# A four-layer graph network on one core: scores collected only while counting, and the later layers cut into groups of row tiles

## The chip, the cores and the metric

The kernel runs on one core of a Trainium2 chip. The metric is the time of one execution in microseconds (us) on the device. Before the change the median of three runs is 1893.42 us (1892.62 to 1893.54). Five engines work side by side, each through its own list of instructions in order: PE (matrix products), DVE (elementwise and reductions), ACT (functions and copies), POOL (here the indirect gathers) and SP (other transfers). They wait for one another by semaphores.

## What is computed

1875 nodes with 256 features, 60000 edges (sorted by destination), and four layers one after another, each followed by adding its result to x and normalising every row:

```python
edge_index = jnp.stack([src, dst])
x = _layernorm(x + _L0_gnn_ref(x, ...), axis=-1)   # attention over edges with 8 edge types, 4 heads
x = _layernorm(x + _L1_gnn_ref(x, ...), axis=-1)   # messages by 2 edge types, summed, then gates and a small network
x = _layernorm(x + _L2_gnn_ref(x, edge_index, ...), axis=-1)   # two convolutions over neighbours
x = _layernorm(x + _L3_gnn_ref(x, edge_index, ...), axis=-1)   # one attention over the heads of a few edges
```

In the first layer every edge has a score per head, `leaky_relu(el + er)`, with `el` from its source and `er` from its destination; a softmax over the edges of each destination weighs the source's transformed row, and the weighted rows are summed by destination. In the second and third layer messages are summed by destination as well, there as a product of a matrix of edge counts (the adjacency) with the messages of all nodes. A convolution of the third layer projects the rows, sums them over neighbours, divides by the count, multiplies by two matrices and divides each row by its length.

## The kernel before

Edges are taken in 469 tiles of 128. Nodes stand in 15 row tiles (`NT`) of 128 rows, 256 columns each. The program goes through these stages:

1. **Tables** (to about 155 us): PE multiplies the nodes by the weights of the eight edge types; the products go to a table in memory with the scores beside each row.
2. **The er stage** (155 to 329): 32 groups of PE products (L1503, L1505, L1517) spread out the destinations' scores. In each, PE broadcasts keys into banks, ACT copies half of them out (L580, L582) and clears a piece of the adjacency (`zero`, L568), DVE turns them into one-hots (L994, L998), and PE selects. Five further products (L1544) end it.
3. **Counting** (329 to 809): 586 steps. In each DVE makes two one-hots (L1037, L1038), PE multiplies them (L1554), ACT copies the counts out of the bank (`a_evac`, L605), and DVE adds them into the adjacency (L1044). One-hots are made eight steps ahead; PE has four banks. DVE's loop is turned every 32 steps.
4. **Softmax** (to 919), **weighted sum** by destination (L1612, to 1157), and then the second, third and fourth layer.

**The gather.** Beside stages 2 and 3 POOL gathers the source row of every edge (L523), one indirect transfer for each of the 469 tiles, in 67 batches (`NGB`) of seven (`GB`). There are three buffers (`NSLOT`). SP stores each batch (`rows_b`), and ACT's `collect(b)` (L561) copies its scores away. Before batch b, POOL waits until batch b - 3 is stored and collected:

```python
if b >= NSLOT:
    pool.wait_ge(r_st[k], 16 * (b // NSLOT))
    pool.wait_ge(s["collected"], b - NSLOT + 1)
```

A collect waits for its batch and stands in ACT's list between other work, so whatever is behind it on ACT waits too. Where collects stand is set by a table of three numbers, `GC_ER, GC_ET, GC_LOOP = 10, 2, 62`: ten in the er stage behind every third group, two among the five products that end it, and the others spread over 576 steps of counting, one after every 11 or 12 evacuations, so that 62 are done by the end of the loop. The last five follow behind the loop. The softmax's scans of the first three quarters need the collects up to 55, those of the last quarter all 67.

**The later layers.** `layer_norm` on DVE works on all 15 row tiles: statistics (L1181), mean and variance (L1184), the root on ACT (`ln_sqrt`), reciprocal, then normalising (L1190). Then PE transposes (`transpose_x`, L1624) all of it in four groups (`GROUPS`: tiles 0 to 3, 4 to 7, 8 to 11, 12 to 14) into the eight banks, ACT and DVE copy one half each (`xt_evac`), and PE waits for all eight copies before it goes on. `bias_parts` splits biases into three terms, seven linked DVE operations. In the second layer `hidden` (L1641) and products (L1657) run, then the aggregation (L1673), then gates (L1693) and the small network in five column blocks. In the third layer each of two rounds projects 15 tiles (L1731), ACT casts the first part of each message (L654) and DVE makes the remainders (`rest`, L1226 to L1228); the aggregation follows, then the output tiles (L1742 to L1745, two banks each), which DVE scales, adds and squares (L1302 to L1304). Only behind the last tile come the root and the division, in the second round also the addition to x (L1317). SP loads the weights of the third layer when the last product of the second is done (L442), the fourth's (L447) when the second round's tiles are done. The fourth layer's products (L1756) are copied out by ACT (L740).

`link` makes DVE wait for its own last result. `large`, a flag that PE computes from the edges (L1617), chooses between two forms of the messages on three engines; here it is 0.

## Time and profile before

| | us |
|---|---|
| median of three runs | 1893.42 |
| profiled execution | 1887.77 |
| its span, first to last instruction | 1886.0 |
| PE busy | 1449.4 (77%) |
| DVE busy | 1150.9 (61%) |
| ACT busy | 761.6 (40%) |
| POOL busy | 540.3 (29%) |
| granted PE clock, mean | 0.763 |

All the trace's times come from the one profiled execution, which is 5.65 us below the median; its own time is 1.77 us more than its span. Busy shares are averages over stages with different limits, so what a stage waits for has to be read from its own rows: a row in order of time has the start, the length, the engine, the line, what it writes and reads, and in brackets how long the engine stood idle before it and what ended that.

### The profile page before, as it was taken

What the parts mean: (1) busy time and instruction counts of PE and PEld (TensorE: products, weight loads), DVE (VectorE), ACT (ScalarE), POOL (GpSimd) and SP (SyncE); (2) the same over time, 40 slices, a digit from 0 to 9 for tenths busy, and PEclk for the clock granted to TensorE, in tenths of its full rate; (3) what the DMA queues carried; (4) which work ended last, traced back from release to release, by engine and by line L of the source; (5) the groups of instructions that cost most, each with busy time, mean ns of one, the idle gap of its engine ahead of it and who ended that gap; (6) DMA issues with size and microseconds to landing.
All of it is one profiled execution on the core that took longest, in us unless ns stands there. A gap on an engine that the chain in (4) does not pass through costs nothing.

```text
span 1886.0 us, 22094 instructions
## 1 busy us (share of the span) xinstructions
PE 1449.4 (77%) x5398; PEld 742.8 (39%) x5398; DVE 1150.9 (61%) x2998; ACT 761.6 (40%) x1163; POOL 540.3 (29%) x517
## 2 busy tenths in 40 slices
PE   5897999777777665511799996989999699999740
PEld 3344654111111111111587775544445444644530
DVE  6314554999999988827899887520912620620627
ACT  1333543777777655510100000357753266056022
POOL 0104555577777777770000000000000000000024
PEclk9997557555555556555699998989999899999875
DMA  4534544455555555562488882000000100000023
GB/s 154 163 136 155 167 144 156 152 182 185 193 189 179 190 195 193 189 194 87 163 293 274 272 265 70 1 25 1 0 1 1 34 0 2 1 1 1 12 56 73
DMA packets 74860, 223.92 MB, mean 119 GB/s; under 512 B 17384, under 2 KB 26516, under 8 KB 74260
## 3 DMA queue, kind: packets, MB, share of 16 engines
q1 hardware_dynamic: 50804, 158.00, 23.8%
q0 software_dynamic: 23968, 64.77, 12.7%
q8 instruction: 53, 0.87, 0.2%
q14 instruction: 35, 0.29, 0.0%
HBM read 140.09 MB, written 82.63 MB: 118 GB/s over the span
## 4 chain that ended last, share of the span: by engine, by line
PE 56%; DVE 16%; POOL 13%; issue 10%; DMA 2%; ACT 2%; DVEq 1%; SPq 0%; POOLq 0%; ACTq 0%
PE bank L1673 16%; POOL arena L523 12%; PE bank L1612 12%; PE bank L1476 5%; PE bank L1517 4%; PE bank L1503 3%; PE bank L1693 2%; PE bank L1745 2%; DVE arena L1037 2%; PE bank L1657 2%; DVE arena L1079 2%; PE bank L1742 2%; DVE arena L1038 1%; DVE adjacency L1044 1%; PE bank L1641 1%
## 5 line engine op out<-in xcount | busy, mean ns | idle before, releaser
L523 POOL DMA_INDIRECT arena<-feat_table,arena x469 | 503.3, 1073 | 290.2 <-issue 235.9
L1554 PE MATMUL bank<-arena 128*128 128x480 f16 x586 | 322.5, 565 | 153.1 <-DVE arena L1038 109.2
L605 ACT ACTIVATE arena<-bank 128x480 uint16<-128x480 f32 x586 | 314.3, 582 | 92.0 <-PE bank L1554 89.5
L1673 PE MATMUL bank<-arena 128*128 128x472 f16 x1440 | 294.9, 369 | 12.0 <-DVE arena L1228 8.1
L531 POOL DMA_INDIRECT arena<-al_table,edge_ends x15 | 14.6, 971 | 977.7 <-DMA al_table<-arena 973.5
L1044 DVE TENSOR_TENSOR adjacency<-adjacency,arena 128x480 uint16 x586 | 232.3, 396 | 19.0 <-ACT arena L605 11.7
L1612 PE MATMUL bank<-arena 128*128 x966 | 229.4, 393 | 0.8 <-issue 0.3
L1554 PEld LDWEIGHTS bank<-arena 128*128 128x128 f16 x586 | 60.6, 103 | 415.3 <-DVE arena L1038 311.5
L1673 PEld LDWEIGHTS bank<-arena 128*128 128x128 bf16 x1440 | 142.7, 99 | 164.4 <-issue 18.4
L1038 DVE TENSOR_SCALAR arena<-iota,arena 128x480 f16<-128x480 f16 x586 | 198.1, 338 | 0.0
L1612 PEld LDWEIGHTS bank<-arena 128*128 128x128 f32 x966 | 175.4, 191 | 55.1 <-issue 33.2
L1135 DVE TENSOR_TENSOR arena<-arena 128x1024 f32<-128x1024 f32 x118 | 139.9, 1212 | 13.1 <-DMA arena<-edge_rows 11.1
L1037 DVE TENSOR_SCALAR arena<-iota,arena 128x128 f16<-128x128 f16 x586 | 142.4, 243 | 0.4 <-ACT adjacency L568 0.4
L715 ACT ACTIVATE arena<-adjacency 128x1888 f16<-128x1888 uint16 x30 | 108.8, 3628 | 50.2 <-PE bank L1673 50.2
L676 ACT ACTIVATE arena<-adjacency 128x1888 f16<-128x1888 uint16 x30 | 109.0, 3637 | 34.5 <-PE bank L1673 34.5
L1476 PE MATMUL bank<-arena 128*128 128x512 f32 x240 | 111.1, 618 | 5.9 <-ACT arena L554 3.0
L637 ACT ACTIVATE ln_rstd<-ln_mean_var 128x15 f32<-128x15 f32 x3 | 0.6, 215 | 264.8 <-DVE ln_mean_var L1186 264.8
L1249 DVE COPY arena<-bank 128x472 f32<-128x472 f32 x12 | 6.9, 641 | 149.6 <-PE bank L1673 149.6
L1142 DVE TENSOR_TENSOR arena<-iota,arena 128x1024 f32<-128x1024 f16 (+1 forms) x61 | 73.7, 1209 | 9.8 <-PE bank L1612 9.5
L1517 PE MATMUL bank<-arena 128*128 x588 | 73.3, 188 | 7.8 <-issue 4.1
L554 ACT ACTIVATE arena<-bank 128x512 f32<-128x512 f32 x60 | 35.8, 597 | 100.4 <-PE bank L1476 96.7
L1517 PEld LDWEIGHTS bank<-arena 128*128 128x128 f16 x588 | 58.7, 105 | 37.8 <-issue 25.0
(291 smaller groups left out, 1525.2 us busy)
## 6 DMA issues: line engine op xcount, KB each, us to landing
edge_rows<-arena SPq DMA_DIRECT2D x67, 910.0 KB, 4.1
arena<-edge_rows SPq DMA_DIRECT2D x117, 520.0 KB, 4.5
feat_table<-arena SPq DMA_DIRECT2D x60, 260.0 KB, 2.1
arena<-feat_table,arena POOLq DMA_INDIRECT x469
arena<-in_w SPq DMA_DIRECT2D x1, 2048.0 KB, 9.7
arena<-in_xT SPq DMA_DIRECT2D x1, 1920.0 KB, 18.3
arena<-in_x SPq DMA_DIRECT2D x1, 1792.0 KB
xt_table<-arena SPq DMA_DIRECT2D x3, 528.0 KB, 3.0
```

Of the source, the lines that this page charges most:

```text
L523: g.indirect_dma_start(out=SLOT[k][:, j, :], out_offset=None, in_=feat_t, in_offset=bass.IndirectOffsetOnAxis(ap=IE[:, GB * b + j:GB * b + ...
L605: a.activation(EV[st % AS].rearrange("p r k -> p (r k)"), PS[4 + st % 4][:, 0:R2 * KW], ACT.Copy)\
L676: a.activation(chunk(CH1, c % 2, wide), ADJ[:, r, :].rearrange("p (n s) -> p n s", s=SH)[:, :, sh], ACT.Copy).then_inc(s["chunk_ready"], 1)
L1037: v.tensor_scalar(OHS[st % AS], iota128[:, :], lo, None, ALU.is_equal)
L1038: v.tensor_scalar(OHK[st % AS], iota480[:, :], key, None, ALU.is_equal).then_inc(s["a_oh"], 1)
L1044: v.tensor_tensor(dst, dst, EV[st % AS], ALU.add).then_inc(s["a_add"], 1)
L1135: v.tensor_tensor(rows, rows, al, ALU.mult).then_inc(s["r_wgt"], 1)
L1476: ins = mm(PS[c][:, :], XT0[:, k, P * t:P * (t + 1)], W0[:, k, 512 * c:512 * (c + 1)], start=(k == 0), stop=(k == 1))
L1517: ins = mm(PS[4 + g % 2][:, 3 * H * k:3 * H * (k + 1)], KO[g % 3][:, lo:lo + P], ERW[:, bass.ds(offs[k], 3 * H)], start=True, stop=True)
L1554: mm(PS[4 + st % 4][:, 0:R2 * KW], OHS[st % AS], OHK[st % AS], start=True, stop=True).then_inc(s["a_mm"], 1)
L1612: mm(BANKS[:, bass.ds(out_at, D)], OHR[:, (st // RG) % ORING, P * (st % RG):P * (st % RG + 1)], FBf[:, bass.ds(places[st % RK] >> 12, D)], ...
L1673: ins = mm(PS[4 * fo + j][:, 0:CW], m[:, P * fo:P * (fo + 1)], ch[:, CW * j:CW * (j + 1)], start=(c == 0 and q == 0), stop=(c == n - 1 and ...
```

## The change

**Collects.** `GC_ER` and `GC_ET` are gone, and with them all collects of the er stage; `GC_LOOP` is 65, counted from 0, so that one stands behind every 8 or 9 evacuations. POOL's list is the same; with three batches gathered it waits for the first collect, which now stands in the counting stage.

**The flag.** The product behind `large` and its copy move from behind the weighted sum to ahead of the er stage; ACT, DVE and PE read it before the later layers.

**The second layer's start.** DVE adds, takes statistics and variances, and normalises by groups of row tiles; PE's transposes are cut by group, with `hidden(0)` and `hidden(1)` between them; the biases are split while the weighted sum ends.

**The third layer's start.** The four biases are loaded behind the second layer's aggregation and split in the second column block; the counts' products (the divisors) move behind the first gate products; in the last block 12 of 15 row tiles are normalised before the last product; the first two chunks of the adjacency are cast by ACT in blocks 2 and 3; PE's transposes go to four banks in turn, and the projection waits for the weights alone.

**Between the rounds, and the fourth layer.** The output tiles take one bank each. DVE takes root, division and, in the second round, addition to x, statistics and normalising group by group behind its tiles; PE's transposes stand among the tiles, and the next products start with the first group. The fourth layer's weights are loaded after the first round, and their columns for the scores (`attention_columns`) are made under the second round's aggregation.

The core of the diff:

```diff
-GC_ER, GC_ET, GC_LOOP = 10, 2, 62
+GC_LOOP = 65
...
+        def xt_bank(n, q):
+
+            return 2 * q if n < 2 else 4 + 2 * (q % 2)
...
+            sp.wait_ge(s["chunk_used"], R2 * SH)
+            for i, b in enumerate((bp1, bl1, bp2, bl2)):
+                sp.dma_start(BROW[1][0:3, D * i:D * (i + 1)], b.broadcast_to([3, D])).then_inc(s["ld_b2"], 16)
             sp.wait_ge(s["x3_mm"], NC)
             for i, w in enumerate((wp1, wl1, wr1, wp2, wl2, wr2)):
                 sp.dma_start(W2L[i], w.rearrange("(k p) n -> p k n", k=2)).then_inc(s["ld_wt2"], 16)
-            for i, b in enumerate((bp1, bl1, bp2, bl2)):
-                sp.dma_start(BROW[0:3, D * i:D * (i + 1)], b.broadcast_to([3, D])).then_inc(s["ld_wt2"], 16)
-
-            sp.wait_ge(s["o_mm"], 2 * NT)
+
+            sp.wait_ge(s["o_mm"], NT)
...
-                if g % 3 == 0 and g:
-                    collect(g // 3 - 1)
...
-                if c % 2:
-                    collect(GC_ER + c // 2)
...
-            got = GC_ER + GC_ET
+            got = 0
             for n in range(A_N):
                 for u in range(AU):
                     a_evac(n, AS + u)
-                    due = GC_ER + GC_ET + (GC_LOOP - GC_ER - GC_ET) * (AU * n + u + 1) // (A_N * AU)
+                    due = GC_LOOP * (AU * n + u + 1) // (A_N * AU)
...
+                if c in (2, 3):
+                    act.wait_ge(s["bias_ready"], 2)
+                    early_cast(0, c - 2)
+                if c == NC - 1:
+                    ln_sqrt(5, 0, NT - 3)
...
+                for q, (t0, t1) in enumerate(GROUPS):
+                    act.wait_ge(s["o_ready"], NT * v + t1)
+                    a.activation(RS[:, t0:t1], RS[:, t0:t1], ACT.Sqrt).then_inc(s["nrm_done"], 1)
+                    if v == 0 and q:
+                        xt_evac(2, q - 1)
+                    if v == 1:
+                        ln_sqrt(7 + q, t0, t1)
+                    if v == 1 and q >= 2:
+                        xt_evac(3, q - 2)
+                if v == 0:
+                    xt_evac(2, 3)
+            xt_evac(3, 2)
+            xt_evac(3, 3)
...
+            dve.wait_ge(s["big_mm"], 1)
+            v.tensor_copy(FLG[:, 0:1], PS[6][:, 0:1]).then_inc(s["flag_ready"], 1)
...
+            def stats(t0, t1):
+                for t in range(t0, t1):
+                    ins = v.bn_stats(ST[:, t, :], X[:, t, :])
+                return ins
+
+            def variance(t0, t1):
+                for t in range(t0, t1):
                     ins = v.bn_aggr(MV[:, t, :], ST[:, t, :])
                 link(ins)
-                v.tensor_scalar(MV[:, :, 1], MV[:, :, 1], EPS, None, ALU.add).then_inc(s["var_ready"], 1)
-                dve.wait_ge(s["std_ready"], lns[0])
-                link(v.reciprocal(RS[:, :], RS[:, :]))
-                for t in range(NT):
+                v.tensor_scalar(MV[:, t0:t1, 1], MV[:, t0:t1, 1], EPS, None, ALU.add).then_inc(s["var_ready"], 1)
...
+            def normalise(n, t0, t1):
+                dve.wait_ge(s["std_ready"], n)
+                link(v.reciprocal(RS[:, t0:t1], RS[:, t0:t1]))
+                for t in range(t0, t1):
...
+            bias_parts(3, 0)
...
+            for q, (t0, t1) in enumerate(GROUPS):
+                for k in (2 * q, 2 * q + 1):
+                    n = min(2, NT - 2 * k)
+                    xv = X[:, 2 * k:2 * k + n, :].rearrange("p t d -> p (t d)")
+                    v.tensor_tensor(xv, xv, PS[k][:, 0:n * D], ALU.add).then_inc(s["ht_add"], 1)
+                dve.wait_ge(s["ht_add"], 2 * (q + 1))
+                link(stats(t0, t1))
+                variance(t0, t1)
+                if q:
+                    normalise(q, *GROUPS[q - 1])
+                if q >= 2:
+                    xt_evac(0, q - 2)
+            normalise(4, *GROUPS[3])
+            xt_evac(0, 2)
+            xt_evac(0, 3)
...
+                if c == 1:
+                    dve.wait_ge(s["ld_b2"], 64)
+                    bias_parts(4, 1)
+                if c == NC - 1:
+                    variance(0, NT - 3)
+                    normalise(5, 0, NT - 3)
...
+            xt_evac(1, 0)
+            xt_evac(1, 1)
+            normalise(6, NT - 3, NT)
+            xt_evac(1, 2)
+            xt_evac(1, 3)
...
+                    for t in range(t0, t1):
+                        dve.wait_ge(s["o_mm"], NT * u + t + 1)
+                        link(v.tensor_scalar(B1[:, t, :], PS[t % 4][:, 0:D], RC[:, t:t + 1], None, ALU.mult))
+                        link(v.tensor_tensor(B1[:, t, :], B1[:, t, :], PS[t % 4][:, D:2 * D], ALU.add))
+                        v.tensor_tensor_reduce(out=REM, in0=B1[:, t, :], in1=B1[:, t, :], scale=1.0, scalar=0.0,
+                                               op0=ALU.mult, op1=ALU.add, accum_out=RS[:, t:t + 1]).then_inc(s["o_ready"], 1)
+                    if u == 1 and q:
+                        normalise(6 + q, *GROUPS[q - 1])
+                    dve.wait_ge(s["nrm_done"], 4 * u + q + 1)
+                    link(v.tensor_scalar(RS[:, t0:t1], RS[:, t0:t1], 1e-12, None, ALU.max))
+                    link(v.reciprocal(RS[:, t0:t1], RS[:, t0:t1]))
+                    for t in range(t0, t1):
+                        if u == 0:
+                            ins = v.tensor_scalar(B1[:, t, :], B1[:, t, :], RS[:, t:t + 1], 0.0, ALU.mult, ALU.max)
+                        else:
+                            ins = v.scalar_tensor_tensor(X[:, t, :], B1[:, t, :], RS[:, t:t + 1], X[:, t, :], ALU.mult, ALU.add)
+                    if u == 0:
+                        ins.then_inc(s["h_ready"], 1)
+                        if q:
+                            xt_evac(2, q - 1)
                     else:
                         link(ins)
-            xt_evac(3)
+                        link(stats(t0, t1))
+                        variance(t0, t1)
+                        if q >= 2:
+                            xt_evac(3, q - 2)
+                if u == 0:
+                    xt_evac(2, 3)
+            normalise(10, *GROUPS[3])
+            xt_evac(3, 2)
+            xt_evac(3, 3)
...
+            pe.wait_ge(s["flag_cmp"], 2)
+            mm(PS[6][:, 0:1], ones[:, :], FLF[:, 2:3], start=True, stop=True).then_inc(s["big_mm"], 1)
...
+            pe.wait_ge(s["ld_wt1"], 16 * 5)
+            pe.wait_ge(s["bias_ready"], 1)
+            transpose_x(0, 0, X, s["ln_done"], 0)
+            transpose_x(0, 1, X, s["ln_done"], 0)
+            xt_ready(0, 0)
             hidden(0)
-            pe.wait_ge(s["bias_ready"], 1)
+            transpose_x(0, 2, X, s["ln_done"], 0)
+            xt_ready(0, 1)
+            hidden(1)
+            transpose_x(0, 3, X, s["ln_done"], 0)
+            xt_ready(0, 3)
...
+            pe.wait_ge(s["cnt_red"], 1)
+            for t in range(NT):
+                w = min(P, NW - P * t)
+                ins = mm(PS[7][0:w, t:t + 1], CNTS[:, P * t:P * t + w], ones[:, 0:1], start=True, stop=True)
+            ins.then_inc(s["cnt_mm"], 1)
...
+            pe.wait_ge(s["ld_wt2"], 96)
             pe.wait_ge(s["bias_ready"], 2)
+            for t in range(4):
+                project(0, t)
             for u in range(2):
-                Wp, Wl, Wr = W2L[3 * u:3 * u + 3]
-                for t in range(NT):
-                    if t >= 4:
-                        pe.wait_ge(s["p_ev"], NT * u + t - 3)
-                    mm(PS[t % 4][:, 0:D], ones16[0:3, :], BP[0:3, 2 * u, :], start=True, stop=False)
-                    for k in range(2):
-                        ins = mm(PS[t % 4][:, 0:D], XT[:, k, P * t:P * (t + 1)], Wp[:, k, :], start=False, stop=(k == 1))
-                    ins.then_inc(s["p_mm"], 1)
+                Wl, Wr = W2L[3 * u + 1:3 * u + 3]
+                for t in range(4, NT):
...
+                    if u == 0 and t in (7, 11):
+                        transpose_x(2, t // 4 - 1, B1, s["h_ready"], 0)
+                    if u == 1 and t == 11:
+                        transpose_x(3, 0, X, s["ln_done"], 8)
                 if u == 0:
-                    transpose_x(2, B1, s["h_ready"], 0)
-            transpose_x(3, X, s["ln_done"], 8)
-
+                    transpose_x(2, 2, B1, s["h_ready"], 0)
+                    pe.wait_ge(s["o_ready"], NT)
+                    for t in range(4):
+                        project(1, t)
+                    transpose_x(2, 3, B1, s["h_ready"], 0)
+            transpose_x(3, 1, X, s["ln_done"], 8)
+            transpose_x(3, 2, X, s["ln_done"], 8)
+            pe.wait_ge(s["o_ready"], 2 * NT)
             pe.wait_ge(s["vl3_done"], 1)
-            for t in range(NT):
-                if t >= 4:
-                    pe.wait_ge(s["t_ev"], t - 3)
-                for k in range(2):
-                    ins = mm(PS[t % 4][:, 0:D + 2 * H], XT[:, k, P * t:P * (t + 1)], WT3[:, k, :], start=(k == 0), stop=(k == 1))
-                ins.then_inc(s["t_mm"], 1)
+            for t in range(4):
+                attend(t)
```

How the order moves, at three places. First ACT's list where the er stage ends and counting begins, before (L568 clears, L594 copies a product of the er stage out, L561 is a collect, L605 an evacuation of counting):

```order
L568 ACTIVATE adjacency<-ones 128x1158
L561 ACTIVATE arena<-arena 128x28
L594 ACTIVATE arena<-bank 74x512
L568 ACTIVATE adjacency<-ones 128x1160
L605 ACTIVATE arena<-bank 128x480 x20
L561 ACTIVATE arena<-arena 128x28
L605 ACTIVATE arena<-bank 128x480 x12
```

and now (L573, L597, L566 and L606 are the same four):

```order
L573 ACTIVATE adjacency<-ones 128x1158
L597 ACTIVATE arena<-bank 74x512
L573 ACTIVATE adjacency<-ones 128x1160
L606 ACTIVATE arena<-bank 128x480 x17
L566 ACTIVATE arena<-arena 128x28
L606 ACTIVATE arena<-bank 128x480 x9
```

The collects ahead of counting are gone; the first stands behind 17 evacuations, the next ones behind 8 or 9 each, where before it was 20 and then 11 or 12.

Second, PE's list from the end of the weighted sum into the second layer, before (L1617 is the flag's product, L1624 the transposes, L1641 `hidden`, L1655 and L1657 the message products):

```order
L1612 MATMUL bank<-arena 128x256
L1617 MATMUL bank<-unsorted_count,ones 128x1
L1624 MATMUL bank<-ident,arena 128x128 x30
L1633 TENSOR_LOAD unsorted_flag
L1633 ISA x2
L1641 MATMUL bank<-arena 128x384 x8
L1655 MATMUL bank<-arena,ones 128x256
L1657 MATMUL bank<-arena 128x256 x2
```

and now (L1673 transposes, L1686 `hidden`, L1709 and L1711 message products):

```order
L1664 MATMUL bank<-arena 128x256
L1673 MATMUL bank<-ident,arena 128x128 x16
L1686 MATMUL bank<-arena 128x384 x4
L1673 MATMUL bank<-ident,arena 128x128 x8
L1686 MATMUL bank<-arena 128x384 x4
L1673 MATMUL bank<-ident,arena 128x128 x6
L1709 MATMUL bank<-arena,ones 128x256
L1711 MATMUL bank<-arena 128x256 x2
```

The transposes, 30 in a row before, stand in pieces of 16, 8 and 6, with a hidden product behind each of the first two.

Third, the end of PE's list, before (L1743 and L1745 belong to the last output tile, L1756 are the fourth layer's products):

```order
L1743 MATMUL bank<-arena,ones 128x256
L1745 MATMUL bank<-arena 128x256 x2
L1624 MATMUL bank<-ident,arena 128x128 x30
L1756 MATMUL bank<-arena 128x264 x30
L155 UNCONDITIONAL_BRANCH
```

and now (L1816 is the end of the last output tile, L1673 transposes, L1793 the fourth layer's products):

```order
L1816 MATMUL bank<-arena 128x256 x2
L1673 MATMUL bank<-ident,arena 128x128 x16
L1793 MATMUL bank<-arena 128x264 x8
L1673 MATMUL bank<-ident,arena 128x128 x6
L1793 MATMUL bank<-arena 128x264 x22
L155 UNCONDITIONAL_BRANCH
```

Eight transposes now stand three tiles ahead of this piece, 16 behind the last tile, and the last six behind the first four tiles of the fourth layer's products (two instructions each).

## Rows read from the trace of the kernel before

**Rows 1.** The page's costliest groups: line, operation, count, busy, mean ns, idle before.

```profile
L523 POOL DMA_INDIRECT arena<-feat_table,arena x469 | 503.3, 1073 | 290.2 <-issue 235.9
```

**Rows 2.** POOL in order of time: start, length (us), engine, line, operation, [idle before].

```profile
341.15 0.94 POOL L523 DMA_INDIRECT arena<-feat_table,arena  x1 [10.56 <-ACT arena L561]
405.74 1.17 POOL L523 DMA_INDIRECT arena<-feat_table,arena  x1 [0.30 <-ACT arena L561]
407.21 0.95 POOL L523 DMA_INDIRECT arena<-feat_table,arena  x1 [0.30 <-issue]
798.41 0.95 POOL L523 DMA_INDIRECT arena<-feat_table,arena  x1 [0.30 <-issue]
851.78 0.94 POOL L523 DMA_INDIRECT arena<-feat_table,arena  x1 [0.30 <-issue]
```

**Rows 3.** ACT in order of time, the last collect.

```profile
854.75 0.23 ACT L561 ACTIVATE arena<-arena 128x28 f32<-128x28 f32 x1 [8.65 <-DMA arena<-feat_table,arena]
```

**Rows 4.** Groups of instructions by line in 345 to 560, counting: count, busy, idle before.

```profile
L523 POOL DMA_INDIRECT arena<-feat_table,arena x151 | 168.4, 1115 | 46.8 <-issue 43.4 <-ACT arena L561 3.4
L1044 DVE TENSOR_TENSOR adjacency<-adjacency,arena 128x480 uint16 x267 | 105.6, 395 | 2.9 <-DVE arena L1057 2.9
```

**Rows 5.** DVE in order of time, the turn of its counting loop.

```profile
407.63 0.20 DVE L1057 COPY arena<-arena 128x64 f32 x1 [1.13 <-issue]
```

**Rows 6.** DVE in order of time, the scans of the first three quarters.

```profile
812.56 6.90 DVE L1079 TENSOR_TENSOR_SCAN arena<-arena 128x384 f32<-128x384 f32 x8
```

**Rows 7.** Busy us of each engine (with counts), clock, DMA: the er stage.

```profile
163.60:307.20 143.60, 135.04 (x792) 81.45 (x792) 77.67 (x133) 66.73 (x125) 84.49 (x87) 0.51 0.50 159
```

**Rows 8.** PE in order of time: the selections of four groups of the er stage.

```profile
168.19 2.58 PE L1517 MATMUL bank<-arena 128*128 x20 [0.30 <-issue]
201.28 2.61 PE L1517 MATMUL bank<-arena 128*128 x20
216.02 2.20 PE L1517 MATMUL bank<-arena 128*128 x20
246.69 2.32 PE L1517 MATMUL bank<-arena 128*128 x20
```

**Rows 9.** DVE and PE in order of time, into the second layer.

```profile
1156.61 4.60 DVE L1162 TENSOR_TENSOR arena<-arena,bank 128x512 f32<-128x512 f32 x8 [8.82 <-PE bank L1612]
1161.27 0.59 PE L1617 MATMUL bank<-unsorted_count,ones 128*128 128x1 f32 x2 [4.70 <-DVE arena L1162]
1184.91 0.28 PE L1655 MATMUL bank<-arena,ones 3*128 3x256 bf16 x1
```

**Rows 10.** PE and DVE in order of time, into the third layer.

```profile
1490.69 3.43 PE L1719 MATMUL bank<-ones,arena 128*128 128x1 f32 x30 [0.70 <-ACT arena L644]
1500.49 0.42 DVE L1226 SCALAR_TENSOR_TENSOR arena<-bank,arena 128x256 f32<-128x256 f32 x1 [2.28 <-ACT arena L654]
1522.96 0.43 DVE L1228 TENSOR_TENSOR arena<-arena 128x256 bf16<-128x256 f32 x1
```

**Rows 11.** Busy us of each engine, clock, DMA share, GB/s: 1486 to 1488.

```profile
1486.00:1488.00 2.00, 2.00 (x11) 2.00 (x10) 2.00 (x7) 0.89 (x2) 0.00 (x0) 0.50 0.09 31
```

**Rows 12.** PE and DVE in order of time, between the two convolutions.

```profile
1633.58 1.13 PE L1745 MATMUL bank<-arena 128*128 128x256 f32 x4
1645.81 0.42 DVE L1226 SCALAR_TENSOR_TENSOR arena<-bank,arena 128x256 f32<-128x256 f32 x1 [1.93 <-ACT arena L654]
```

**Rows 13.** DVE and ACT in order of time, into the fourth layer.

```profile
1780.09 0.48 DVE L1302 TENSOR_SCALAR arena<-bank,recip_count 128x256 f32<-128x256 f32 x1 [0.73 <-PE bank L1745]
1782.27 6.03 DVE L1317 SCALAR_TENSOR_TENSOR arena<-arena,ln_rstd 128x256 f32<-128x256 f32 x15
1788.34 5.00 DVE L1181 BATCH_NORM_STATS2 ln_stats<-arena 128x6 f32<-128x256 f32 x15
1795.25 4.93 DVE L1190 TENSOR_SCALAR arena<-arena,ln_mean_var,ln_rstd 128x256 f32<-128x256 f32 x15
1821.34 0.39 ACT L740 ACTIVATE arena<-bank 128x264 f32<-128x264 f32 x1 [0.50 <-PE bank L1756]
```

More of the change, by code:

```diff
@@ L706, in _ @@
                 a.activation(X2, PS[7][:, 0:CN], ACT.Relu, bias=BC[:, 19:20]).then_inc(s["x2_ev"], 1)
[L707 to L708 removed]
+            ln_sqrt(6, NT - 3, NT)
+            for q in range(4):
+                xt_evac(1, q)
             for v in range(2):
                 def messages2(wide):
[L712 to L716 removed]
                     for t in range(NT):
```

268 lines of the change are left out of this document (121 added, 147 removed).

## Prediction, made before the changed kernel ran

> **What bounds the kernel now.** I read the page first. PE has the largest busy share, but the costliest line is POOL's gather, 469 instructions, 503 us busy [rows 1]. A share does not say who waits, so I went to the instructions in order of time. POOL takes up again at 341.15 after standing 10.56 us for ACT's collect. From there to the gather at 798.41 lie 323 intervals, 1.416 us each, and 40 more reach the last gather at 851.78 [rows 2]. So 364 of the 469 gathers are issued in the counting stage and 105 before it, in the er stage. Between the 364 POOL has nothing but its own 0.30 of issue: it is the bound of this half. ACT says the same from the other side: its last collect, at 854.75, stood 8.65 us for gathered rows [rows 3], and the softmax cannot start its last quarter before that collect. After 852 POOL is off the path, and PE and DVE alternate through the layers, with gaps at each change of layer.
>
> **The gather.** The change takes the 12 collects out of the er stage, and POOL may be only three batches of seven ahead of them. So 21 gathers run in the er stage in place of 105, and 448 remain for counting. What does one cost there? In 345 to 560, where collects keep no one waiting, 151 gathers fit into 215 us, 1.424 each, and DVE makes 267 steps, 0.805 each [rows 4]. Two neighbours show what sets the price: the gather at 405.74 takes 1.17 plus 0.30, 1.47 in all, while DVE runs its one-hots; the one at 407.21 takes 0.95 plus 0.30, 1.25 [rows 2], and in just that stretch DVE stands at the head of its turn [rows 5].
>
> The new pace asks for a collect every 576/65 = 8.86 steps, 7.13 us of DVE's work, while seven gathers take 9.97. So from about the sixth batch on ACT stands at each collect, its evacuations queue behind, PE's four banks fill, and DVE stands too. While DVE stands, POOL runs at 1.25, about 15% cheaper. With T for the time of a batch, T = 9.97 - 0.15 (T - 7.13), so T = 9.6 and a gather takes 1.37. The start: the first collect stands behind 17 evacuations where the next one stood behind 20, 2.4 us earlier; the er stage gives 5 back and a flag takes 0.9 (both below). POOL restarts at 341.15 - 2.4 - 5 + 0.9 = 334.65, the last gather comes 447 x 1.37 = 612.4 later, at 947, **95.3 us after** 851.78. What follows it is the same chain: two batches, some 18 us, lie behind the last collect of the loop, and the scans of the first three quarters, 6.9 us [rows 6], fit into them.
>
> Bounds: 1.25 for every gather gives 42 us, 1.47 for every one 140.
>
> **The er stage, with POOL standing.** PE is busy 135.0 of 143.6 us at the lower clock, DVE 77.7, ACT 66.7 [rows 7]. A collect is a short copy on an ACT that is half idle; removing it frees nothing by itself. But PE's groups are shorter where POOL stands part of the time: seven groups from 168.19 to 201.28 take 4.73 each with POOL issuing without a pause, seven from 216.02 to 246.69 take 4.38 [rows 8]. What is idle on PE, 8.6 us, is about the most that can come back, and the first groups still run beside the 21 gathers. I take 5 of 0 to 9. The Trainium skill, "SBUF — State Buffer", section "SBUF: two separate sides", says that PE and ACT have ports of their own and wait for no one; by it the er term would be 0 and the whole 1965. The rows differ with POOL's work, so I keep 5 but let 0 into the range. The test for repeated edges (a matmul, a copy on DVE) now stands ahead of the er weights, on the path to the er stage: the matmul takes 0.59 [rows 9], with copy and hand-over 0.9.
>
> **Into the second layer.** DVE's work stays: 8 adds, 4.6 us [rows 9], and per tile 0.33 of statistics and 0.33 of normalising, as in [rows 13]. Cut in four groups, transposes and the first two hidden products run between. Following the order: a group is two adds (1.15), four statistics (1.3), variances (0.5), and then the group before it is normalised (1.6). The first group is ready 7.7 us after the adds begin, the second at 12.3; the first hidden block runs 13.7 to 16.6, the second 18.3 to 21.1, the last transposes and copies end at 22.7. The first message product starts at 1156.61 + 22.9 = 1179.5 in place of 1184.91 [rows 9]: **5.4 gained**. The bias split (seven short operations, 5.5 us) moves into DVE's wait for the last placements, 8.8 us; without that wait it would be back on the path.
>
> **Into the third layer.** Twelve tiles are normalised while DVE waits for the last product; the second bias split (6.9 us) runs in DVE's wait for a product, the first two chunk casts (3.6 each) in ACT's; without those waits they would cost what they take. Projection then starts when the weights are in, and their traffic is as good as over from 1486 [rows 11]. DVE's first remainder moves from 1500.49 to 1489.3, and the fifteen no longer have the hole behind ACT's casts: 21 us in place of 22.9 up to 1523.4 [rows 10], 13.1 gained. Against it the counts, 3.43 us of PE [rows 10], move from behind the bias split to between the first two gate products, where PE is the path. **9.7** net.
>
> **Between the two convolutions.** PE is busy to 1634.7, and DVE's remainders begin at 1645.81 [rows 12]. Now 16 transposes (2.8 us) run inside the output tiles, so PE ends 2.8 later; then eight transposes, four projections (5.1) and only then the last six transposes, whose copies ACT and DVE must make before the first message. The remainders begin at about 1646.4, later by 0.6, and a hole of 2.3 behind the casts is gone. **1.5 gained**; this edit mostly gives back what it takes.
>
> **Into the fourth layer.** Before, adds, statistics and normalising (6.0, 5.0, 4.9 us) stand one after another behind the last output tile; that tile and its norm take 2.18 from 1780.09 to 1782.27, 1.41 and 0.77 [rows 13]. Now they run group by group, and DVE becomes the bound: 15 x 1.41 + 4 x 0.8 = 24.4 for the tiles, 6.0, 5.0, 1.9 for variances, 6.1 with four reciprocals, 2.4 for four copies, 45.8 in all from 1748 on, with waits 1797; the attention columns go into DVE's idle time under the aggregation. The last transposes end at 1798.4, ACT's first copy of the layer's output is out at 1799.3 and eleven behind the fourth, at 0.89, end at 1809.6, in place of 1821.7 [rows 13]: **12 gained**.
>
> Sum: 95.3 - 5.4 - 9.7 - 1.5 - 12.0 = **+66.7**. The profiled execution took 1887.77 us and goes to 1954.5; the median of the runs is 5.65 higher, so 1893.42 + 66.7 = **1960**.
>
> **Rivals.**
> A, the gathers are as cheap as POOL alone can make them: ACT's stalls let POOL run at 1.25 throughout. For it: the gather at 407.21. Against: DVE still works some 70% of each batch. 447 x 0.12 = 54 less: 1906. Chance 0.07.
> B, every gather in counting is locked out, 1.47 throughout: 447 x 0.10 = 45 more, 2005. Even unstalled counting shows 1.424, so I give it 0.05. The Trainium skill, same page and section, would have it so: while DVE runs an operation that uses both its ports, POOL cannot write descriptors. By that rule moving gathers from the er stage to under the one-hots is the wrong way; the two gathers above agree with it, but for DVE's pauses.
> C, the groups gain nothing: small pieces leave PE cold, and each hand-over costs what it hides. For it: the first products after each gap take longer. 1960 + 28.6 = 1989. Chance 0.06.
> D, the other side: in the er stage PE is granted the upper clock once POOL stands. Then DVE's 77.7 us of work bound the 143.6, counting and POOL begin up to 61 us earlier than I have it, and the gather costs 34. With the groups at their best (38) that is 1889; it is faster than before from about 67 us of er time on, or less with better groups. Against: PE runs at the lower clock there while it is busy nearly without a gap, and nothing ties that to POOL. Chance 0.03.
>
> **How the numbers follow.** The forecast has 0.79. Its own range: gathers at 1.32 to 1.42 (22 either way), er stage 0 to 9 (+5, -4), layers 18 to 38 (+11, -9): about 1932 to 1990. To hold 8 in 10 I stretch it to **1926 to 1996**, which takes in C and leaves out A, B and D. A change of 0.2%, 3.8 us, is what a measurement can tell. Only D, and the far end of A with the best of the groups, come there: faster 0.03, same 0.02, slower 0.95.
>
> **What would show it.** POOL stands from about 184 to 335 after 21 gathers, then issues without a wait to about 947, at 1.37. ACT's idle time before collects grows to well over 200 us; counting ends some 20 us before the gather. The third layer's remainders begin some 11 us sooner behind the last product, the fourth layer's copies end 12 sooner behind the aggregation. Wrong if the last gather lies before 900, or if the layers after it are not 18 to 38 us shorter.

## The result, and the profile after

| | before, us | changed, us |
|---|---|---|
| median | 1893.02 (8 runs, 1886.47 to 1894.63) | 1957.18 (8 runs, 1950.81 to 1960.37) |
| profiled execution | 1887.77 | 1946.02 |
| span | 1886.0 | 1944.3 |
| PE, DVE, ACT, POOL busy | 1449.4, 1150.9, 761.6, 540.3 | 1400.4, 1157.0, 732.0, 540.5 |
| granted PE clock, mean | 0.763 | 0.773 |

The changed kernel takes 1.0336 times as long, 95% interval 1.0317 to 1.0354: 64.2 us by the medians, where 66.7 was summed. The profiled execution of the changed kernel lies 11 us below its median, that of the kernel before 5.3, so the two traces show less of it: 58.3 us of span.

The page of the changed kernel, its costliest groups (columns as in [rows 1]; L528 is the gather, L566 a collect, L1068 DVE's add):

```profile
L528 POOL DMA_INDIRECT arena<-feat_table,arena x469 | 503.4, 1073 | 386.4 <-issue 239.2
...
L1068 DVE TENSOR_TENSOR adjacency<-adjacency,arena 128x480 uint16 x586 | 234.2, 400 | 148.5 <-ACT arena L606 142.3
...
L566 ACT ACTIVATE arena<-arena 128x28 f32<-128x28 f32 x67 | 15.1, 225 | 323.4 <-DMA arena<-feat_table,arena 323.4
```

POOL's work is the same to 0.1 us; its idle time has grown from 290.2 [rows 1] to 386.4, by 96. ACT stands 323.4 us at collects, and DVE 142.3 for the evacuations behind them. POOL in order of time (columns as in [rows 2]) shows where:

```profile
155.70 1.01 POOL L528 DMA_INDIRECT arena<-feat_table,arena  x1 [97.51 <-issue]
...
181.64 0.95 POOL L528 DMA_INDIRECT arena<-feat_table,arena  x1 [0.30 <-issue]
329.15 0.94 POOL L528 DMA_INDIRECT arena<-feat_table,arena  x1 [146.57 <-ACT arena L566]
...
387.88 1.16 POOL L528 DMA_INDIRECT arena<-feat_table,arena  x1 [0.30 <-issue]
389.35 0.95 POOL L528 DMA_INDIRECT arena<-feat_table,arena  x1 [0.30 <-issue]
...
947.05 0.95 POOL L528 DMA_INDIRECT arena<-feat_table,arena  x1 [0.30 <-issue]
```

POOL issues 21 gathers, stands 146.57 us for the first collect, and then 447 intervals of 1.382 us, a mix of long and short gathers as in the two lines from 387.88 on, lead without a pause to 947.05, 95.3 later than the 851.78 of [rows 2].

Behind the gather, five lines of DVE and ACT mark the borders of the layers (first add into the second layer, last product added there, first remainder of the third, ACT's last copy of the fourth) and one PE's first message product:

```profile
1252.06 1.28 DVE L1233 TENSOR_TENSOR arena<-arena,bank 128x512 f32<-128x512 f32 x2 [3.25 <-PE bank L1664]
1275.53 0.26 PE L1709 MATMUL bank<-arena,ones 3*128 3x256 bf16 x1 [1.29 <-ACT arena L668]
1575.07 0.69 DVE L1309 TENSOR_TENSOR arena<-arena,bank 128x512 f32<-128x512 f32 x1 [3.67 <-PE bank L1772]
1584.29 0.42 DVE L1251 SCALAR_TENSOR_TENSOR arena<-bank,arena 128x256 f32<-128x256 f32 x1 [2.42 <-ACT arena L658]
1720.32 0.42 DVE L1251 SCALAR_TENSOR_TENSOR arena<-bank,arena 128x256 f32<-128x256 f32 x1
1879.28 0.39 ACT L762 ACTIVATE arena<-bank 128x264 f32<-128x264 f32 x1 [0.50 <-PE bank L1793]
```

From the first add to the end it was 1886.0 - 1156.61 = 729.4 [rows 9]; now it is 1944.3 - 1252.06 = 692.2, 37 us shorter in these two executions.

### The profile page after: what moved, and what is told of

The parts are those of the page before. It is cut to its first block, busy times and chain, and to the rows that moved or that the text cites. A ratio compares the mean times of both kernels' runs of the same rounds, so it can differ in the third digit from the quotient of the medians.

```text
span 1944.3 us, 22161 instructions
## 1 busy us (share of the span) xinstructions
PE 1400.4 (72%) x5398; PEld 734.8 (38%) x5398; DVE 1157.0 (60%) x3024; ACT 732.0 (38%) x1176; POOL 540.5 (28%) x517
## 4 chain that ended last, share of the span: by engine, by line
PE 52%; POOL 24%; DVE 11%; issue 9%; DMA 2%; ACT 1%; SPq 0%; DVEq 0%; POOLq 0%; ACTq 0%
POOL arena L528 24%; PE bank L1727 15%; PE bank L1664 11%; PE bank L1523 5%; PE bank L1566 3%; PE bank L1552 3%; PE bank L1747 2%; PE bank L1711 2%; DVE arena L1103 2%; PE bank L1686 1%; PE bank L1816 1%; PE bank L1593 1%; DMA arena<-in_xT 1%; PE bank L1813 1%; PE bank L1793 1%
## 5 line engine op out<-in xcount | busy, mean ns | idle before, releaser
L528 POOL DMA_INDIRECT arena<-feat_table,arena x469 | 503.4, 1073 | 386.4 <-issue 239.2
L1603 PE MATMUL bank<-arena 128*128 128x480 f16 x586 | 287.0, 553 | 318.1 <-ACT arena L606 269.2
L1068 DVE TENSOR_TENSOR adjacency<-adjacency,arena 128x480 uint16 x586 | 234.2, 400 | 148.5 <-ACT arena L606 142.3
L606 ACT ACTIVATE arena<-bank 128x480 uint16<-128x480 f32 x586 | 282.9, 594 | 19.4 <-PE bank L1603 19.0
L1603 PEld LDWEIGHTS bank<-arena 128*128 128x128 f16 x586 | 60.6, 103 | 544.7 <-issue 337.2
L566 ACT ACTIVATE arena<-arena 128x28 f32<-128x28 f32 x67 | 15.1, 225 | 323.4 <-DMA arena<-feat_table,arena 323.4
L1566 PE MATMUL bank<-arena 128*128 x588 | 71.9, 189 | 3.0 <-issue 2.2
```

The lines of the kernel that those rows point to most:

```text
L528: g.indirect_dma_start(out=SLOT[k][:, j, :], out_offset=None, in_=feat_t, in_offset=bass.IndirectOffsetOnAxis(ap=IE[:, GB * b + j:GB * b + ...
L606: a.activation(EV[st % AS].rearrange("p r k -> p (r k)"), PS[4 + st % 4][:, 0:R2 * KW], ACT.Copy)\
L1068: v.tensor_tensor(dst, dst, EV[st % AS], ALU.add).then_inc(s["a_add"], 1)
L1566: ins = mm(PS[4 + g % 2][:, 3 * H * k:3 * H * (k + 1)], KO[g % 3][:, lo:lo + P], ERW[:, bass.ds(offs[k], 3 * H)], start=True, stop=True)
L1603: mm(PS[4 + st % 4][:, 0:R2 * KW], OHS[st % AS], OHK[st % AS], start=True, stop=True).then_inc(s["a_mm"], 1)
```

## The experiments

Medians are given with the ratio to the kernel before on the same chip and its 95% interval. Its median there was 1893.2, 1892.8 and 1892.8 in the three groups of runs (the first four experiments, the next four, the last two).

### The two halves apart

First the groups alone (the changed kernel with the collects as they were):

```diff
-GC_LOOP = 65
+GC_ER, GC_ET, GC_LOOP = 10, 2, 62
...
+                if g % 3 == 0 and g:
+                    collect(g // 3 - 1)
...
+                if c % 2:
+                    collect(GC_ER + c // 2)
```

> The changed kernel with the collects of the kernel before put back (10 in the er stage, 2 among the products that end it, 62 by the end of counting): the groups and the moved flag alone. Theory (the two halves of the change add up; the gather's loss is the collects' alone and the layers gain what the two traces show, 37 us): last gather at 850 to 853 as before, median 1893 - 37 = 1856, between 1850 and 1862. Rival 1 (the layers gain only because they come 95 us later or on a chip rested by PE's idle counting stage): 1880 to 1893. Rival 2 (the gains are only the 28.6 that the prediction summed): 1864.

Measured: 1862.47, ratio 0.9844 (0.9827 to 0.986), last gather at 854.61, 1.6 later than expected. That is 30.7 us less, nearer to the 28.6 of the prediction than to the 37 of the two traces, so the theory's 37 fails and rival 1 is out.

Then the collects alone (the kernel before without its 12 early collects, 65 in counting):

```diff
-GC_ER, GC_ET, GC_LOOP = 10, 2, 62
+GC_ER, GC_ET, GC_LOOP = 0, 0, 65
...
-                if g % 3 == 0 and g:
-                    collect(g // 3 - 1)
...
-                if c % 2:
-                    collect(GC_ER + c // 2)
```

> The kernel before with the collects alone moved: none in the er stage, 65 spread over counting, later layers as before. Theory (additive): 21 gathers in the er stage, the last gather at 945 to 949, the er stage 8 us shorter all the same, layers as before, median 1893 + 95 = 1988, between 1980 and 1996. Rival (the shorter er stage comes from the moved flag or from the groups): er stage as long as before, last gather some 8 us later, median about 1996 or above.

Measured: 1985.15, ratio 1.0487 (1.0468 to 1.0507), 92 us more; last gather at 941.09, 4 sooner than expected. The er stage runs from PE's first selection to DVE's first add of counting. In the kernel before that is from 168.19 [rows 8] to the first of these lines, in the changed kernel from the second to the third:

```profile
330.12 0.41 DVE L1044 TENSOR_TENSOR adjacency<-adjacency,arena 128x480 uint16 x1 [2.02 <-ACT arena L605]
...
166.12 0.94 PE L1566 MATMUL bank<-arena 128*128 x7 [0.28 <-issue]
320.34 0.41 DVE L1068 TENSOR_TENSOR adjacency<-adjacency,arena 128x480 uint16 x1 [2.35 <-ACT arena L606]
```

It takes 154.7 us with the collects alone, as in the changed kernel (154.2), against 161.9 before and 160.8 with the groups alone: so what goes with the collects shortens it, and the flag and the groups have at most 1 us of it. The halves add up to within 3 us: 92.0 - 30.7 = 61.3, and 64.2 was measured for both.

### Fewer collects in counting, and more in the er stage

The change leaves open whether ACT's 323 us at the collects are a cost or a shadow. The changed kernel with 48 collects in counting:

```diff
-GC_LOOP = 65
+GC_LOOP = 48
```

> The changed kernel with 48 collects in place of 65 spread over counting, one behind every 12 evacuations, the last 19 behind the loop; still none in the er stage. Theory (POOL is the bound, ACT's standing at the collects is only its shadow): DVE runs nearly unstalled at 0.81 per step, counting ends near 810 to 830 in place of 932, and yet the time is no better: gathers cost 1.41 to 1.42 in place of 1.38, the last one comes at 955 to 975, median 1962 to 1985. Rival (the loss is ACT standing at collects that come too early): with the standing gone some 90 us come back, median about 1870.

Measured: 1957.81, ratio 1.0347 (1.0327 to 1.0367), the same as the changed kernel. The rival is out; the theory holds, though time and last gather lie a little under its ranges. DVE and POOL of this run in order of time:

```profile
788.36 0.41 DVE L1068 TENSOR_TENSOR adjacency<-adjacency,arena 128x480 uint16 x1 [0.26 <-DVE adjacency L1068]
```

```profile
787.87 1.05 POOL L528 DMA_INDIRECT arena<-feat_table,arena  x1 [0.30 <-issue]
789.23 0.95 POOL L528 DMA_INDIRECT arena<-feat_table,arena  x1 [0.30 <-issue]
...
953.78 0.94 POOL L528 DMA_INDIRECT arena<-feat_table,arena  x1 [0.30 <-issue]
```

Counting ends at 788.8, 143 us before it does in the changed kernel (931.6), and not one of them is seen at the end: POOL goes on to 953.78. Where an engine stands tells nothing of the end when another one is the bound. Counting ended earlier than expected, since ACT hardly stood (44.7 us up to 785).

Five collects put back into the er stage, as a dose between none and ten:

```diff
-GC_LOOP = 65
+GC_ER, GC_LOOP = 5, 65
...
+                if g % 6 == 0 and g:
+                    collect(g // 6 - 1)
```

> The changed kernel with five collects put back into the er stage, behind every sixth group, and the other 60 of 65 spread over counting. If every collect there lets POOL issue seven more gathers ahead of counting, and a gather in counting costs 1.38: 56 gathers in the er stage, 35 x 1.38 = 48 us less, some 3 given back by a longer er stage, last gather near 902 in place of 947, median 1957 - 45 = 1912 (1904 to 1920): about halfway. Rival (the first few collects give nothing, since counting has room for the rest, or all is given back): 1945 or more.

Measured: 1913.9, ratio 1.0119 (1.0082 to 1.0155), last gather at 907.78: 43 us of median back for 35 gathers, 39 of it at the last gather.

And more than before, one behind every second group, two among the products, 47 spread over counting:

```diff
-GC_LOOP = 65
+GC_ER, GC_ET, GC_LOOP = 15, 2, 64
...
+                if g % 2 == 0 and g:
+                    collect(g // 2 - 1)
```

> The changed kernel with more collects in the er stage than before, not fewer: one behind every second group from the third on (15), 2 among the products that end it, the other 47 of 64 spread over counting. If what counts is how many gathers are issued before counting: POOL issues without a pause to the 126th gather (18 batches) at about 320 to 325, the other 343 take 1.42 each, the last gather comes near 808 (800 to 820), 45 us before the 852 of the kernel before; the er stage is up to 6 us longer; with the layers' 37: median 1893 - 45 - 37 = 1811, between 1803 and 1830. Rival (a collect in the er stage holds up ACT, and PE behind it, so that the er stage grows by as much as POOL gains): er stage over 20 us longer, median 1840 or more.

Measured: 1815.34, ratio 0.9585 (0.9568 to 0.9602). Groups of this run by line (count, busy, mean ns, idle before), first POOL in the er stage, 160 to 310, then in counting, 345 to 560, then the last gather:

```profile
L528 POOL DMA_INDIRECT arena<-feat_table,arena x119 | 115.0, 966 | 36.3 <-issue 36.0 <-ACT arena L566 0.3
```

```profile
L528 POOL DMA_INDIRECT arena<-feat_table,arena x150 | 170.3, 1135 | 45.7 <-issue 42.7 <-ACT arena L566 3.0
```

```profile
808.42 0.95 POOL L528 DMA_INDIRECT arena<-feat_table,arena  x1 [0.30 <-issue]
```

POOL hardly stands from its first gather to its last, and a gather in the er stage costs 0.97 + 0.30 against 1.13 + 0.30 in counting: early gathers are cheaper too. This kernel beats both, by 78 and 142 us. The four kernels lie nearly on a line: 21, 56, 105 and 137 gathers begun ahead of the first add of counting (the expectation had counted 126 for the last) end the gather at 947.05, 907.78, 851.78 and 808.42, 1.1, 1.1 and 1.4 us sooner per gather (in the last step POOL's standing of 10.56 ahead of counting [rows 2] goes as well).

### What lengthens the er stage

In the four kernels it takes 154.2, 158.3, 161.9 and 164.5 us, some 0.1 more per gather, yet collects go with gathers. So the last kernel again, with the copies left out of the early collects:

```diff
+                if b < GC_ER:
+                    act.sem_inc(s["collected"], 1)
+                    return
```

> The kernel with early collects (e3_early), whose 15 collects in the er stage wait and release POOL, but leave out the copy itself (the scores of these batches are zero, so the first layer is not the right one). From the first selection of the er stage to the first add of counting it took 164.5 us in e3_early, 154.2 in the changed kernel, which has 21 gathers and no collect there. If the gathers lengthen the er stage: 162 to 165 still. If ACT's copies do (15 x 0.23 = 3.5 us of ACT, each in front of what PE waits for): 161 or less, down to 155 if nothing else does.

Measured: 164.0 (one run, 1816.02). The copies do not lengthen it. Nor does ACT's waiting at the early collects: in 160 to 310 of the kernel with early collects it does not stand at one of the 15.

```profile
L566 ACT ACTIVATE arena<-arena 128x28 f32<-128x28 f32 x15 | 3.5, 231 | 0.0
```

What is left goes with the gathers, be it POOL's work or the transfers, which were not told apart. PE's selections by line in 164 to 302 of the kernel with early collects, and in 164 to 293 of the changed kernel:

```profile
L1570 PE MATMUL bank<-arena 128*128 x572 | 70.8, 189 | 7.9 <-DVE arena L1022 3.7 <-DVE arena L1026 2.1 <-issue 1.4
```

```profile
L1566 PE MATMUL bank<-arena 128*128 x572 | 69.8, 189 | 1.5 <-issue 0.7
```

The selections themselves take 189 ns in both; PE waits more for DVE's comparisons, whose means differ by 12 ns at most. What delays them was not tried; it stays open.

### What makes a gather 1.17 us

The prediction had put the longer gathers down to DVE's one-hots. Two runs leave out one kind of DVE's work each:

```diff
-                    onehots(AS + u, SK[:, 0, u:u + 1], SK[:, 1, u:u + 1])
+                    v.memset(OHK[(AS + u) % AS][:, 0:2], 0.0).then_inc(s["a_oh"], 1)
```

> The changed kernel with DVE's one-hots of counting left out from the ninth step on (a 2-column memset stands in their place, PE multiplies the first eight steps' one-hots again and again, so the adjacency is not the right one); the adds, the evacuations, the collects and the gathers stay. It asks what makes a gather 1.17 us long rather than 0.95. If it is DVE's one-hots: nearly all gathers at 0.95 + 0.30, the last one at 329 + 447 x 1.25 = 888, time 59 us under the changed kernel's, about 1898. If it is DVE's adds, or any work of DVE: gathers at 1.13 or more in two of three, last gather 930 to 947, time 1940 to 1957.

```diff
-                v.tensor_tensor(dst, dst, EV[st % AS], ALU.add).then_inc(s["a_add"], 1)
+                v.memset(EV[st % AS][:, 0, 0:2], 0).then_inc(s["a_add"], 1)
```

> The opposite of e6_onehots: the changed kernel with DVE's adds into the adjacency left out (a 2-column memset in their place, so the adjacency stays empty), one-hots kept. If the one-hots lengthen the gathers: more than half of them still 1.17, last gather 935 to 947, time about 1945 to 1957. If the adds do: all at 0.95, last gather 888, about 1898.

Measured: 1928.1 without one-hots (ratio 1.0198, 1.0171 to 1.0225), 1900.74 without adds (1.0052, 1.0036 to 1.0068); last gathers at 920.54 and 899.73, where 947.05 had been. The gathers in 345 to 560, by line: in the changed kernel, without one-hots, without adds:

```profile
L528 POOL DMA_INDIRECT arena<-feat_table,arena x156 | 168.7, 1081 | 47.5 <-issue 47.2 <-ACT arena L566 0.3
```

```profile
L528 POOL DMA_INDIRECT arena<-feat_table,arena x164 | 165.3, 1008 | 50.0 <-issue 50.0
```

```profile
L528 POOL DMA_INDIRECT arena<-feat_table,arena x169 | 163.5, 967 | 51.5 <-issue 51.5
```

Over the 0.95 of an undisturbed gather it is 131 ns with both, 58 with the adds alone, 17 with the one-hots alone. Neither theory holds in its pure form: neither kind alone makes the whole, and the adds weigh more. The Trainium skill, "SBUF — State Buffer", section "SBUF: two separate sides", counts besides the operations that use both ports also those with two inputs in SBUF, as the adds have, among those that keep out a POOL operation that reads SBUF, and says that the loser is blocked for the whole instruction. That the adds matter agrees. Of DMAs that POOL issues, though, the same section reports that copies in the two-port mode stalled them and `tensor_tensor`, the form of these adds, did not; here the adds lengthened the gathers most, and the measurement decides. The size settles nothing about a full block: an add takes 0.40 us, so a wait for the end of one that is running would lie between 0 and 0.40, and the gathers beside unbroken DVE work were 0.22 longer.

### Two places in the later layers

The kernel with early collects, with the counts' products moved into PE's hole in the last column block of the second layer:

```diff
             gates(0)
-            pe.wait_ge(s["cnt_red"], 1)
...
                 if c + 1 < NC:
                     gates(c + 1)
+                else:
+                    pe.wait_ge(s["cnt_red"], 1)
+                    pe.wait_ge(s["gate_ev"], 6 * c + 1)
...
+                        ins = mm(PS[0][0:w, t:t + 1], CNTS[:, P * t:P * t + w], ones[:, 0:1], start=True, stop=True)
```

> The kernel with early collects (e3_early), and the counts' products moved once more: from between the first two gate products to PE's hole of 3.9 us in the last column block of the second layer, where it waits for DVE (they go to a bank whose gate is read out; DVE takes the divisors there). e3_early took 1815.3. Theory 1 (where they stand now the counts' products are 3.43 us of path, and it is the hole that lets PE's clock fall for the rest of that block, which takes 3.9 us more than the same products do in the block ahead): 3.4 + 3.9 = 7.3 us less, 1808, the granted clock of that block near 1.0. Theory 2 (only the products' own time is path, the clock falls as before): 1812. Rival (they cost nothing where they are): 1815.

Measured: 1807.48 (1805.13 to 1811.86), ratio 0.9566 (0.9546 to 0.9587), the fastest of all; 7.9 under the kernel it was made from, whose interval it still overlaps. PE in order of time, the hole and the block behind it:

```profile
1422.23 3.35 PE L1764 MATMUL bank<-ones,arena 128*128 128x1 f32 x30
1426.31 2.78 PE L1770 MATMUL bank<-arena 128*128 128x384 f32 x4 [0.73 <-DVE arena L1296]
...
1435.35 1.22 PE L1778 MATMUL bank<-arena 128*128 128x256 f32 x2
```

The products now fill the hole, and from the second layer's aggregation (PE's last product of it) to its last product added it takes 84.7 in place of 87.9. But the block behind still runs at the lower level: 1.22 for what took 0.70 a block before. Theory 1 gave the right total for a reason of which half is wrong: the products' 3.2 us are shown, the clock of that block did not move (0.52 in the kernel with early collects, 0.51 here), and the other 4.7 us of the medians are not pinned to a place. The two traces differ further on as well, between the convolutions (44.3 us at clock 1.00 against 47.4 at 0.93), but so do runs that have the same code there.

The casts of the first two chunks put back behind the 7th and 11th message:

```diff
-                    early_cast(0, c - 2)
...
-                    early_cast(1, 0)
-                    early_cast(1, 1)
...
                         message(t, t % 4, wide)
+                        if t in (6, 10):
+                            cast2(v, (t - 6) // 4, wide)
```

> The kernel with early collects (e3_early), with one part of the groups undone: ACT casts the first two chunks of each convolution behind the 7th and the 11th message again, not ahead of the messages. The prediction gave these casts only the holes of 2.3 us in each round's remainders: 4.6 in all, 1820. Theory from the traces (a hole makes PE wait, and PE then begins the aggregation at the lower clock, 35 products in place of 50 in its first 10 us): per round about 3.2 for the remainders and 2.9 for the aggregation, 12 in all, 1827. Rival (nothing, ACT has time there): 1815.

Measured: 1820.74, ratio 0.963 (0.9614 to 0.9646), 5.4 more by the medians, nearer to the prediction's 4.6 than to the 12 that I had read from the traces. DVE's remainders of this run show the hole:

```profile
1460.67 0.42 DVE L1251 SCALAR_TENSOR_TENSOR arena<-bank,arena 128x256 f32<-128x256 f32 x1
1464.28 0.42 DVE L1251 SCALAR_TENSOR_TENSOR arena<-bank,arena 128x256 f32<-128x256 f32 x1 [2.40 <-ACT arena L662]
```

The aggregation's first 10 us, from its first product on (columns as in [rows 7], products behind PE's busy time, clock third from the end): first round before; first and second round of the changed kernel; first round of this run, with holes; first round of the run with sparse collects, without them.

```profile
1523.56:1533.56 10.00, 10.00 (x36) 4.33 (x37) 0.00 (x0) 2.09 (x1) 0.00 (x0) 0.70 0.00 0
...
1604.12:1614.12 10.00, 10.00 (x51) 4.93 (x52) 0.00 (x0) 3.87 (x2) 0.00 (x0) 1.00 0.00 1
1740.13:1750.13 10.00, 10.00 (x36) 4.24 (x37) 3.12 (x8) 2.16 (x1) 0.00 (x0) 0.71 0.01 2
...
1474.88:1484.88 10.00, 10.00 (x42) 4.51 (x43) 0.00 (x0) 3.33 (x1) 0.00 (x0) 0.83 0.00 1
...
1611.98:1621.98 10.00, 10.00 (x42) 4.58 (x43) 0.00 (x0) 3.33 (x1) 0.00 (x0) 0.83 0.00 1
```

So the changed kernel's own second round, without a hole, began as low as the kernel before: one pair of rounds shows nothing of the casts. Over all traces with these layers, eleven of the 18 rounds without holes began at 1.00 and seven at 0.70 to 0.87, while the six with holes (this run, the kernel before and the collects alone) began at 0.70 to 0.83. That the holes cost clock as well is therefore likely, and not shown. Nor is the 4.6 shown part by part: in the traces of this run and the kernel with early collects the holes cost 3.4 and the two aggregations 3.4 more, the stage between them gives 3.0 back at a higher clock, and the er stage happens to begin 3.1 later.

## Why the prediction was right, and where not

**The result.** 1960 forecast, 1957.18 measured: slower, inside the range and inside the forecast's own case.

**The gather, +95.3 summed, 95.3 measured.** Two errors of 5.5 us cancelled. POOL took up at 329.15, not 334.65: the er stage gave 7.7 (161.9 to 154.2) where I took 5 of 0 to 9, it began 2.1 sooner, where I had reckoned 0.9 later for the flag, and the last 2.2 of the 12.0 are the earlier place of the first collect. The 2.1 are chance: over the 12 traces the er stage begins between 165.3 and 168.8, with no order by kernel. Against it a gather cost 1.382, not 1.37. The reason behind that price, "while DVE runs its one-hots", named the weaker half of DVE's loop; the sum did not depend on it, since it took both prices from rows in which one-hots and adds ran together. Counting ended 16 us before the gather's end, where I had said some 20.

**Into the second layer, -5.4.** 4.8: from the first add to the first message product 23.5 us, where I had 22.9, in place of 28.3 [rows 9]; 24.2 to 24.9 in the other traces with these layers.

**Into the third, -9.7.** The first remainder comes 9.2 us behind the last product added, against 21.4 before (1479.11, the same add, to 1500.49 [rows 10]), 12.2 gained for 11.2; the fifteen take 19.7, another 3.2 for 1.9. The counts' products were on the path as said; moving them away gave 3.2. What I had not seen is PE's clock: the last column block ran at the lower level to its end, with pairs of products of 1.22 that took 0.70 before, 2.5 us in that trace. Net, from the first message product to the last remainder, it is 10.1, near the 9.7 because these errors cancel.

**Between the convolutions, -1.5.** 5.3 in this trace. The remainders begin 44.3 behind the aggregation, 47.5 before, where I had 0.6 more; the fifteen take 19.6 in place of 21.8, as forecast. PE's last products of the aggregation, first before, then in the changed kernel:

```profile
1596.79 1.56 PE L1673 MATMUL bank<-arena 128*128 128x472 f16 x7
...
1674.83 1.16 PE L1727 MATMUL bank<-arena 128*128 128x472 f16 x5
```

The step that failed in this trace is "PE ends 2.8 later": it ended 0.2 later, since its first output tiles ran at the upper clock this time, the mean over that stage being 1.00 against 0.93. In the kernel with early collects, at 0.93, PE ends 3.2 later, as said, and the remainders begin at 47.4, as before: there the start gives 0.1 and the hole 1.4, the forecast's 1.5.

**Into the fourth, -12.0.** ACT's last copy ends 64.8 behind the aggregation in place of 79.6, 14.8 gained; in the runs with the groups alone and with early collects some 12.5.

**All layers.** 28.6 summed; 30.7 by the medians of the groups alone, 28.0 by those of the changed kernel against the collects alone. The 37 of the two traces carry the clock of two executions; a sum held against one trace would have seemed 8 us short. 2.9 of them are the first round's aggregation, 71.9 us from first to last product in place of 74.8, since it began at the upper clock; the sum does not have it. Other traces show the scatter: from the first add to the end it is 736 with the collects alone (729 before), and 695 to 703 in the runs with the groups alone and with 0 (sparse), 5 and 15 early collects (692 here).

**The rivals.** A would have ended the gather at 893, B at 992; it was 947. B's price is real, though, while DVE never pauses: with 48 collects, 125 of 149 gathers between 345 and 560 took 1.15 or more, and 93 of 98 between 830 and 955, with counting over, took 0.95 or so, so that the total came out the same. C is out by the run with the groups alone. D is out: the er stage ran at 0.50 with POOL standing (185 to 300). By the rule that the prediction drew from the Trainium skill, "SBUF — State Buffer", section "SBUF: two separate sides", that PE waits for no one, the er term was 0: the selections' own length did not change, which agrees, but PE waited less for DVE, and the stage gave 7.7.

## What to carry to other kernels

A producer with a ring of buffers earns its keep in the stage where it has little to compete with; a consumer's step that is cheap there (0.23 us here) can be worth seven producer steps later, so place it by what it releases, not by what it costs. When one queue is the bound, idle time elsewhere, here 323 us of it, can be worth nothing: look for the last wait that ends, and move that queue's start. Judge gains of a few us by medians of several runs and by one-part kernels, since one trace against another can differ by as much through the clock alone.

## What was not expected

The adds, not the one-hots, lengthen a gather most (58 against 17 ns in the mean). DVE's scans do so more than either: while they and the operation ahead of them ran behind counting (932.28 to 940.98), five gathers took 1.39 to 1.55 us. The scans, and three of the gathers:

```profile
934.08 6.90 DVE L1103 TENSOR_TENSOR_SCAN arena<-arena 128x384 f32<-128x384 f32 x8
...
935.17 1.47 POOL L528 DMA_INDIRECT arena<-feat_table,arena  x1 [0.30 <-issue]
936.94 1.40 POOL L528 DMA_INDIRECT arena<-feat_table,arena  x1 [0.30 <-issue]
938.64 1.39 POOL L528 DMA_INDIRECT arena<-feat_table,arena  x1 [0.30 <-issue]
```

And PE, busy without a gap for 3.35 us on the counts' products (one column each), was granted the lower clock, 0.51, in the block behind them all the same.
